# Graph layers on eight cores: Chebyshev features without the degrees, probabilities scaled on GpSimd

### What does this kernel compute?

```python
h = relu(layernorm(x))                       # layer 1: Chebyshev, K = 4
d = sum(adj, -1) ** -0.5
L = eye - d[:, None] * adj * d[None, :]
polys = [eye, L, 2*L@L - eye, ...]
x = x + sum_k (polys[k] @ h) @ weight[k] + bias

h1 = tanh(h @ enc_w + enc_b)                 # layer 2: two attentions, MLP
for a in (1, 2):
    q, k, v = tanh(h @ w + b) for each
    att = softmax(q k^T * adj - NEG * (1 - adj), axis=2)
    h_next = att @ v
x = x + mlp(concat(h2, h3))

x = x + relu(norm_adj @ (h @ kernel))        # layer 3: norm_adj from adj + eye
t = adj @ h                                  # layer 4
x = x + where(t > 0.5, t / t, 0 * t)
```

### What does the change do?

1. The features of the Chebyshev layer are normed without `d_inv` (no `scale_root` there). The highest term, fresh from the weights, is multiplied by `dinv` for the first propagation; the three lower terms are multiplied by `d_inv` in PSUM by ScalarE (`weigh_terms`), ahead of the first fold.
2. In the attention each row of `probs` is multiplied by its inverse sum on GpSimd (`scale_probs`) before it is transposed. The reciprocals go block by block. `spread_inv` and `copy_inv` go; the product with the values is copied by ScalarE (`take_attended`) instead of multiplied by VectorE.
3. The adjacency is turned through two PSUM banks instead of four, the feature turns use the other two.
4. The host lays `x` and `adj` out by partition, and the output likewise.
5. All four step lists are new, and the fillers go from 8 and 5 matmuls to 6.

```diff
-BUSY = (8, 5)
+BUSY = (6,)
 "tensor":
-  turn_a0-0 busy0-0 turn_a1-0 busy1-0 turn_a0-1 turn_a2-0 turn_a3-0 ht_cheb_0-0 turn_a1-1 turn_a2-1 cheb_weights_0-0
-  ht_cheb_1-0 turn_a3-1 cheb_weights_1-0 prop0_first-0 prop0_0-0 prop0_1-0 ht_cheb_0-1 fold0_0-0
+  ht_cheb_0-0 turn_a0-0 ht_cheb_1-0 turn_a1-0 busy0-0 cheb_weights_0-0 ht_cheb_0-1 turn_a2-0 turn_a3-0
+  cheb_weights_0-1 turn_a0-1 cheb_weights_1-0 turn_a1-1 prop0_first-0 prop0_0-0 prop0_1-0 turn_a2-1
+  fold0_0-0 turn_a3-1 fold0_1-0 ht_cheb_1-1 prop1_first-0 prop1_0-0 prop1_1-0 cheb_weights_1-1
...
 "scalar":
+  row_sum0-0 copy_a0-0 ht_cheb_0-0 row_sum1-0 copy_a1-0 row_sum2-0 ht_cheb_1-0 row_sum3-0 row_sum0-1
+  ht_cheb_0-1 copy_a2-0 copy_a3-0 row_sum1-1 weigh_terms_0-0 copy_a0-1 copy_a1-1 copy_y0_0-0
+  weigh_terms_1-0 copy_y0_1-0 row_sum2-1 row_sum3-1 copy_a2-1 ht_cheb_1-1 copy_a3-1 copy_y1_0-0
...
 "gpsimd":
+  root_cheb_0-0 root_cheb_1-0 root_cheb_0-1 roots_0-0 mask_bias0-0 root_cheb_1-1 roots_1-0 roots_0-1
...
+def low_terms(g, h):
+    return g.bank[:, 2 + h, 0:ROWS * K * C].rearrange("p (i w) -> p i w", w=K * C)[:, :, 0:(K - 1) * C]
-def ht_bank(g, l, h):
-    return g.bank[:, 2 * l + h, 0:NP]
+def ht_bank(g, h):
+    return g.bank[:, 2 + h, 0:NP]
+def adj_bank(g, i):
+    return g.bank[:, i % 2, :]
 # GpSimd
-                    pool.wait_ge(*((g.root_done, 3 * (h + 1)) if l == NORM_CHEB else (g.dinv_done, 1)))
-                    by = g.d_inv[:, r] if l == NORM_CHEB else g.dinv[:, RB:][:, r]
+                pool.wait_ge(g.dinv_done, 1)          # scale_root is left for the third layer alone
+            def scale_probs(i):
+                def f(g, a):
+                    pool.wait_ge(g.inv_done, 4 * a + i + 1)
+                    gp.tensor_scalar(g.probs[:, i, :], g.probs[:, i, :], g.inv_total[:, i:i + 1], None, ALU.mult)\
+                        .then_inc(g.scaled, 1)
 # ScalarE
+            def weigh_terms(g, h):
+                act.wait_ge(g.u_split, nth(0, h))
+                act.wait_ge(g.root_done, 3 * h + 2)
+                for i in range(ROWS):
+                    n = h * ROWS + i
+                    terms = low_terms(g, h)[:, i, :]
+                    sc.activation(terms, terms, ACT.Copy, scale=g.d_inv[:, n:n + 1]).then_inc(g.terms_done, 1)
-            def copy_inv(g, a):
-                act.wait_ge(g.inv_ready, a + 1)
-                sc.activation(g.inv_row[:], inv_bank(g, a), ACT.Copy).then_inc(g.inv_copied, 1)
+            def take_attended(h):
+                def f(g, a):
+                    act.wait_ge(g.pv_ready, nth(a, h))
+                    sc.activation((g.h2_t, g.h3_t)[a][:, cols(h)], pv_bank(g, h), ACT.Copy).then_inc(g.attended, 1)
 # VectorE
                     if p:
                         dve.wait_ge(g.fold_ready, nth(p - 1, h))
+                        dve.wait_ge(g.root_done, 3 * (h + 1))
                     else:
                         dve.wait_ge(g.cheb_ready, h + 1)
-                        dve.wait_ge(g.root_done, 3 * (h + 1))
-                    terms, d = term_bank(g, h, K - 1 - p), over_channels(g.d_square[:, r])
+                        dve.wait_ge(g.root_done, 3 * h + 1)
+                    terms, d = term_bank(g, h, K - 1 - p), over_channels((g.d_square if p else g.dinv)[:, r])
-            def invert(g, a):
-                dve.wait_ge(g.probs_done, 4 * a + 4)
-                ve.reciprocal(g.inv_total[:], g.total[:]).then_inc(g.inv_done, 1)
-            def attend(h):
-                def f(g, a):
-                    dve.wait_ge(g.pv_ready, nth(a, h))
-                    dve.wait_ge(g.inv_copied, a + 1)
-                    ve.tensor_tensor((g.h2_t, g.h3_t)[a][:, cols(h)], pv_bank(g, h), g.inv_row[:, cols(h)], ALU.mult)\
-                        .then_inc(g.attended, 1)
+            def invert(i):
+                def f(g, a):
+                    dve.wait_ge(g.probs_done, 4 * a + i + 1)
+                    ve.reciprocal(g.inv_total[:, i:i + 1], g.total[:, i:i + 1]).then_inc(g.inv_done, 1)
 # TensorE
             def turn_a(i):
                     pe.wait_ge(g.a_loaded[i], 16)
+                    if i >= 2:
+                        pe.wait_ge(g.a_low, i - 1)
             def turn_h(l):
-                    if l == NORM_CHEB:
-                        pe.wait_ge(g.a_low, h + 1)
             def cheb_weights(g, h):
-                pe.wait_ge(g.a_low, 3 + h)
             def fold(p):
                     if p == 0:
                         pe.wait_ge(weights_split, 2)
+                        pe.wait_ge(g.terms_done, ROWS * (h + 1))
             def turn_probs(i):
-                    pe.wait_ge(g.probs_done, 4 * a + i + 1)
+                    pe.wait_ge(g.scaled, 4 * a + i + 1)
-            def spread_inv(g, a):
-                pe.wait_ge(g.inv_done, a + 1)
-                pe.wait_ge(g.pt_low, 4 * a + 3)
-                for i in range(RB):
-                    mm = te.transpose(inv_bank(g, a)[:, block_cols(i)], g.inv_total[:, i:i + 1].to_broadcast([P, P]),
-                                      ident[:])
-                mm.then_inc(g.inv_ready, 1)
 # host
+def by_partition(v):
+    b, n, c = v.shape
+    return v.reshape(b, n // P, P, c).transpose(0, 2, 1, 3)
```

More of the change, by code:

```diff
@@ L43 @@
[L43 to L56, removed]
-    "scalar": """
[L58 to L72, removed]
@@ L73 @@
-    "vector": """
[L74 to L103, removed]
@@ L104 @@
-    "gpsimd": """
-        prepare_identities-0 root_cheb_0-0 root_cheb_1-0 roots_0-0 scale_cheb_0-0 roots_1-0 scale_cheb_1-0
-        roots_0-1 root_cheb_0-1 scale_cheb_0-1 root_cheb_1-1 roots_1-1 mask_bias0-0 scale_cheb_1-1
-        add_cheb_bias-0 more_roots-0 prepare_enc-0 mask_bias1-0 add_cheb_bias-1 root_enc_0-0 root_enc_1-0
-        root_enc_0-1 root_enc_1-1 split_k.1-0 split_q.1-0 mask_bias2-0 mask_bias0-1 mask_bias3-0
-        more_roots-1 mask_bias1-1 split_v.1-0 mask_bias2-1 split_q.1-1 split_k.1-1 split_v.1-1 mask_bias3-1
-        add_mlp_bias-1 add_mlp_bias-0 split_q.2-0 split_k.2-0 split_v.2-0 split_q.2-1 split_k.2-1
-        split_v.2-1 root_gcn_0-0 root_gcn_1-0 scale_gcn_0-0 scale_gcn_1-0 root_gcn_0-1 scale_gcn_0-1
-        root_gcn_1-1 scale_gcn_1-1 root_last_0-0 root_last_1-0 root_last_0-1 root_last_1-1""".split(),
+        ht_cheb_0-0 turn_a0-0 ht_cheb_1-0 turn_a1-0 busy0-0 cheb_weights_0-0 ht_cheb_0-1 turn_a2-0 turn_a3-0
@@ new lines @@
+        cheb_weights_0-1 turn_a0-1 cheb_weights_1-0 turn_a1-1 prop0_first-0 prop0_0-0 prop0_1-0 turn_a2-1
+        fold0_0-0 turn_a3-1 fold0_1-0 ht_cheb_1-1 prop1_first-0 prop1_0-0 prop1_1-0 cheb_weights_1-1
+        fold1_0-0 fold1_1-0 prop0_first-1 prop2_first-0 prop2_0-0 prop0_0-1 prop0_1-1 fold2_0-0 fold0_0-1
+        prop2_1-0 fold0_1-1 fold2_1-0 prop1_first-1 prop1_0-1 prop1_1-1 fold1_0-1 ht_enc_0-0 fold1_1-1
+        encode_0-0 prop2_first-1 ht_enc_1-0 prop2_0-1 prop2_1-1 encode_1-0 fold2_0-1 fold2_1-1 keys_0.1-0
@@ new lines @@
+        keys_1.1-0 queries_0.1-0 queries_1.1-0 values.1-0 scores0.1-0 ht_enc_0-1 ht_enc_1-1 scores1.1-0
+        encode_0-1 encode_1-1 scores2.1-0 keys_0.1-1 keys_1.1-1 scores3.1-0 queries_0.1-1 turn0.1-0
+        turn1.1-0 queries_1.1-1 values.1-1 scores0.1-1 scores1.1-1 turn2.1-0 attend_0.1-0 turn3.1-0
+        scores2.1-1 turn0.1-1 scores3.1-1 attend_1.1-0 queries_0.2-0 turn1.1-1 queries_1.2-0 keys_0.2-0
+        keys_1.2-0 turn2.1-1 attend_0.1-1 scores0.2-0 scores1.2-0 turn3.1-1 queries_0.2-1 values.2-0
@@ new lines @@
+        scores2.2-0 attend_1.1-1 turn0.2-0 keys_0.2-1 queries_1.2-1 keys_1.2-1 scores3.2-0 turn1.2-0
+        scores0.2-1 turn2.2-0 scores1.2-1 attend_0.2-0 scores2.2-1 turn3.2-0 scores3.2-1 values.2-1
+        turn0.2-1 attend_1.2-0 mlp1_first_0-0 mlp1_first_1-0 mlp1_0-0 turn1.2-1 mlp1_1-0 mlp2_0-0 turn2.2-1
+        mlp2_1-0 turn3.2-1 mlp3_0-0 mlp3_1-0 attend_0.2-1 attend_1.2-1 mlp1_first_0-1 mlp1_0-1
+        mlp1_first_1-1 mlp1_1-1 mlp2_0-1 mlp2_1-1 mlp3_0-1 prop3_first-0 mlp3_1-1 prop3_0-0 prop3_1-0
@@ new lines @@
+        fold3_0-0 fold3_1-0 prop3_first-1 prop3_0-1 prop3_1-1 fold3_0-1 fold3_1-1 prop4_first-0 prop4_0-0
+        prop4_1-0 fold4_0-0 fold4_1-0 prop4_first-1 prop4_0-1 prop4_1-1 fold4_0-1 fold4_1-1""".split(),
+    "scalar": """
+        row_sum0-0 copy_a0-0 ht_cheb_0-0 row_sum1-0 copy_a1-0 row_sum2-0 ht_cheb_1-0 row_sum3-0 row_sum0-1
+        ht_cheb_0-1 copy_a2-0 copy_a3-0 row_sum1-1 weigh_terms_0-0 copy_a0-1 copy_a1-1 copy_y0_0-0
+        weigh_terms_1-0 copy_y0_1-0 row_sum2-1 row_sum3-1 copy_a2-1 ht_cheb_1-1 copy_a3-1 copy_y1_0-0
+        copy_y1_1-0 weigh_terms_0-1 weigh_terms_1-1 copy_y2_0-0 copy_y0_0-1 copy_y0_1-1 copy_y2_1-0
+        copy_y1_0-1 copy_y1_1-1 ht_enc_0-0 ht_enc_1-0 copy_y2_0-1 copy_y2_1-1 encode_0-0 encode_1-0
+        lay_bias.1-0 keys.1-0 queries_0.1-0 round_k.1-0 round_v.1-0 queries_1.1-0 values.1-0 round_q.1-0
+        ht_enc_0-1 ht_enc_1-1 exp0.1-0 encode_0-1 encode_1-1 exp1.1-0 lay_bias.1-1 keys.1-1 exp2.1-0
```

(117 more changed lines are left out.)

29 lines of the change are left out of this document (15 added, 14 removed).

### What does the profiler show before the change?

The page is one execution under the profiler, slowest core; times in us unless marked ns, Lnnn a source line. Parts: engine busy times, 40 slices in busy tenths (PEclk is TensorE's granted clock), DMA queues, the critical chain, the costliest instruction groups (busy, mean ns, idle before and its releaser), DMA issues.

```text
span 110.0 us, 2045 instructions; the slowest of 8 cores (109.1 to 110.0 us)
## 1 busy us (share of the span) xinstructions
PE 99.8 (91%) x667; PEld 83.3 (76%) x667; DVE 80.9 (74%) x302; ACT 63.3 (58%) x149; POOL 44.1 (40%) x81
## 2 busy tenths in 40 slices
...
DMA packets 3594, 3.80 MB, mean 35 GB/s; under 512 B 2304, under 2 KB 2432, under 8 KB 3584
## 3 DMA queue, kind: packets, MB, share of 16 engines
...
...
HBM read 3.41 MB, written 0.26 MB: 33 GB/s over the span
## 4 chain that ended last, share of the span: by engine, by line
PE 64%; DVE 16%; POOL 7%; DMA 6%; ACT 2%; issue 2%; SPq 0%; DVEq 0%; POOLq 0%
PE banks_g L897 11%; PE banks_g L1044 10%; PE banks_g L1030 7%; DMA a_nat_g<-adj 6%; POOL rstd_g L386 5%; PE banks_g L1007 5%; PE banks_g L944 4%; DVE stats_g L630 3%; PE banks_g L973 3%; PE banks_g L988 2%; PE banks_g L980 2%; DVE h_nat_g L669 2%; PE banks_g L880 2%; PE banks_g L1011 2%; PE banks_g L863 2%
## 5 line engine op out<-in xcount | busy, mean ns | idle before, releaser
L386 POOL TENSOR_TENSOR rstd_g<-vareps_g,nhalf 128x2 f32<-128x2 f32 x16 | 11.1, 703 | 37.7 <-DVE vareps_g L646 37.7
L897 PE MATMUL banks_g<-at_hi_g,u_pair_g 128*128 128x256 f32 x80 | 21.0, 297 | 0.2 <-DVE u_pair_g L678 0.2
L897 PE MATMUL banks_g<-at_lo_g,u_pair_g 128*128 128x256 f32 x80 | 19.7, 281 | 0.0
L518 ACT ACTIVATE y_t_g<-banks_g 128x256 f32<-128x256 f32 x20 | 7.6, 384 | 20.4 <-PE banks_g L897 19.9
L897 PEld LDWEIGHTS banks_g<-at_hi_g,u_pair_g 128*128 128x128 f32 x80 | 15.1, 189 | 0.6 <-DVE u_pair_g L678 0.4
L897 PEld LDWEIGHTS banks_g<-at_lo_g,u_pair_g 128*128 128x128 f32 x80 | 15.1, 189 | 0.0
L748 DVE TENSOR_TENSOR banks_g<-banks_g,a_nat_g 128x512 f32<-128x512 f32 x16 | 11.1, 693 | 2.3 <-PE banks_g L1007 1.6
L568 ACT ACTIVATE probs_g<-probs_g,negmax_g 128x512 f32<-128x512 f32 x16 | 11.7, 732 | 1.5 <-DVE negmax_g L759 1.5
L767 DVE TENSOR_TENSOR pt_lo_g<-banks_g,pt_hi_g 128x512 fp32r<-128x512 f32 x16 | 10.9, 684 | 1.5 <-ACT pt_hi_g L575 1.3
L575 ACT ACTIVATE pt_hi_g<-banks_g 128x512 fp32r<-128x512 f32 x16 | 9.5, 604 | 4.1 <-PE banks_g L1030 4.0
L759 DVE CUSTOM_DVE_ANT_0 probs_g<-banks_g,gate_g 128x512 f32<-128x512 f32 x16 | 11.0, 688 | 0.4
...
## 6 DMA issues: line engine op xcount, KB each, us to landing
...
```

Source lines behind the costliest of these rows:

```text
L386: root = gp.tensor_tensor(g.rstd[:, r], g.vareps[:, r], nhalf[:, 0:ROWS], ALU.pow)
L897: mm = te.matmul(y_bank(g, h), g.u_pair[:, j, :, :].rearrange("p a c -> p (a c)"), at[:, j, cols(h)], start=(j == 0 and at is g.at_hi), st ...
```

### How long did it take before?

| | before |
|---|---|
| median of 3 runs | 111.66 us |
| the profiled execution | 111.79 us, span of its slowest core 110.0 us |
| spans of the eight cores | 109.1 to 110.0 us |
| granted TensorE clock | 0.994 to 1.0 of full speed |
| TensorE (PE) busy | 99.8 us, 91% |
| VectorE (DVE) busy | 80.9 us, 74% |
| ScalarE (ACT) busy | 63.3 us, 58% |
| GpSimd (POOL) busy | 44.1 us, 40% |
| HBM read, written | 3.41 MB, 0.26 MB |

### What did the forecast say?

TensorE was taken as the limit from about 17 to 105 us, starved before that. From 111.7 us, 2.3 us for the start and 1.8 us for transposes came off and 0.4 us latency was added: 108.0 us, range 105.8 to 110.3.

### Did it help?

Run time went up by 2.9%.

| | before | after |
|---|---|---|
| median | 112.16 us (4 runs) | 115.17 us (4 runs) |
| ratio to before | | 1.029, 95% interval 1.021 to 1.038 |
| the profiled execution | 111.79 us, span 110.0 us | 115.74 us, span 113.8 us |
| PE busy | 99.8 us, 91% | 98.5 us, 87% |
| DVE busy | 80.9 us | 79.3 us |

The changed kernel is slower by 3%. TensorE has 1.3 us less to do and still ends 3.8 us later, so the time went into waits. The ratios leave out disturbed executions, so that they are not quotients of two medians: here one of 548.25 us of the kernel before, whose others took 111.58, 111.66 and 112.65 us, and further down two of the kernel without scalings, of 110.51 and 116.43 us.

A forecast was written before the change was run, and what follows sets the result against it.

The forecast's parts named there:

- GpSimd takes 16 scalings of about 0.63 us: In the attention, GpSimd scales the probability blocks, 10 us in all, on an engine busy 4.88 of 10 us.
- The charge of 0.4 us for latency: Scaling latency between exponent and transpose, mostly hidden by the new lists, adds 0.4 us.
- The other side: In the attention, blocks wait for reciprocals and queued scalings; TensorE stalls 6.4 us, ending near 114 us; slower: chance 0.08.
- The start: Taking degrees out of the chain starts the first propagation 2 to 3 us earlier, near 16 us; counted as 2.3 us.
- The attention without the transposes: Four groups of four transposes that spread the inverse sums go, saving 1.8 us of a saturated TensorE.
- TensorE as the limit from 17 to 105 us: TensorE bounds the kernel from about 17 to 105 us, busy 10.00 of 10.00 us in mid-attention.
- off the chain: ScalarE's extra PSUM scaling of terms is four to eight short operations that do not lengthen the chain of waits.

The follow-up runs named there:

- first part alone: Kernel before with only the Chebyshev part, host layout, fillers and step lists up to the attention changed; 110.77 us, ratio 0.991.
- the fast scaling: Changed kernel with the GpSimd scaling written as two operations, multiply by the column of inverse sums, then add 0.0; 107.27 us, ratio 0.958.

### Why was the prediction wrong?

The forecast was 108.0 us (105.8 to 110.3), faster with a chance of 0.70. Measured was 115.17 us against 112.16 us, a ratio of 1.029 (1.021 to 1.038).

**The main cause.** The prediction priced one scaling of a 128 x 512 block of probabilities on GpSimd at 0.63 us; in the changed kernel it takes 1.57 us. Sixteen of them are 25.0 us instead of 10. TensorE's matmuls then wait 5.3 us for them between 40 and 90 us, and 0.7 us for a split of k, which stands on GpSimd's list behind them; GpSimd's busy time from 45 to 90 us goes from 18.1 to 36.9 us. With the same multiplication written with a second operation, adding 0.0, and everything else as in the changed kernel, one scaling took 0.69 us and the kernel 107.27 us, 0.958 (0.950 to 0.966) of before. That one argument of one instruction separates 7.9 us.

**The step that failed** was "GpSimd takes 16 scalings of about 0.63 us". The price came from the mask bias (the adjacency less 1, times a large constant), which is recorded as the same instruction on the same shape, but it adds and then multiplies: two operations. The scaling has one. The row looked like a match in engine, operation, shape and type, and the form of the instruction is not shown in it. The charge of 0.4 us for latency rested on this price, and with it that charge is right: the spans of the cores average 104.76 us with scalings of 0.69 us (four executions) and 104.33 us with none (two), 0.4 us less. The ratios of the two, 0.958 (0.950 to 0.966) and 0.955 (0.949 to 0.961), do not tell them apart. With this price true, the whole forecast holds: 107.27 us lies inside its range.

**The other side was named, with the wrong trigger.** The prediction's strongest way to a slower kernel was that transposes wait for reciprocals and queued scalings, about 0.4 us for each of 16 blocks, ending near 114 us. The waits of TensorE's matmuls for the scalings were 5.3 us in 7 places, 0.33 us for each of 16 blocks on average. The prediction laid them to the queues; they came from the duration. With the same queues and the scaling of 0.69 us these waits are gone. That the time came out near 114 us does not bear out the trigger. And 0.08 for the slower side was low for a price that no row of the same form showed.

Where the time went shows in four points of TensorE's work, in us from the start of the core's span: the first matmul for the keys, the first transpose of probabilities, the last matmul of the products with the values, and the end. Each row is the slowest core of a profiled execution; only the last is a core that kept its full clock, since the slowest had lost some:

| kernel | first keys | first transpose of probabilities | last product with the values | end |
|---|---|---|---|---|
| before | 39.0 | 46.7 | 88.8 | 110.0 |
| changed, scaling of 1.57 us | 36.9 | 46.6 | 92.7 | 113.8 |
| changed, scaling of 0.69 us | 36.1 | 45.8 | 84.1 | 105.1 |
| changed, no scaling | 36.5 | 46.2 | 84.2 | 105.2 |
| first part alone | 35.4 | 44.2 | 86.0 | 106.9 |

From the first keys to the last product it is 49.8 us before, 55.8 us in the changed kernel and 48.0 us with the fast scaling.

**The start: right in mechanism; alone it brings less at the end.** The first propagation was forecast near 16 us, from 18.6 us, and was on the chain at 16.5 us. The first keys of the attention come 2.1 us earlier in the changed kernel and 2.9 us earlier with the fast scaling, for 2.3 us in the sum. The first transpose comes no earlier than before (46.6 against 46.7 us), but the scaling is not the reason: the new list puts more keys and queries ahead of it. From the first keys to the first transpose it is 9.7 us in all three changed kernels, even with no scaling, and 7.7 us before. With the first part of the change alone, the cores at full clock had a mean span of 107.4 us against 109.6 us before, 2.2 us less, but the kernel, whose time is that of its slowest core, gained only 1.0 us (ratio 0.991, 0.987 to 0.994). There the old lists of the attention also take 0.8 us longer from the first keys to the last product, 50.6 us, at full clock.

**The attention without the transposes: right.** Four groups of transposes went, 1.8 us of TensorE. With the fast scaling, the stretch from the first keys to the last product is 1.8 us shorter than before (48.0 against 49.8 us). What the transposes give of it, and what the new lists, was not taken apart.

**TensorE as the limit from 17 to 105 us: too broad.** In the kernel before, the chain of waits leaves TensorE from 31.0 to 35.2 us, from 38.8 to 44.3 us, and for most of 90.8 to 101.5 us. No term of the sum hangs on this.

**ScalarE: the work was right, "off the chain" was not.** Eight half-width copies took 0.38 us each, for four of 0.61 us, and eight scalings of terms in PSUM 0.40 us each. ScalarE's busy time rises by 3.3 us. Two of the scalings of terms are on the chain at 18.2 us, with 0.70 us, ahead of the row sums of graph 1. The kernels with the fast scaling or with none have this work too and are 4.2 and 4.5% faster than before; what it costs them was not measured.

The Trainium skill, in "GPSIMD Engine Reference", section "Engine selection", calls one-input work on GpSimd "roughly line-rate" beside VectorE. The mask bias agrees, 0.62 us where VectorE takes 0.69 us for a product of two tensors of this shape, and so does the two-operation scaling at 0.69 us. The scaling as written, with one tensor as input as well, took 1.57 us, and with a constant in place of the column 1.49 us. There the page and the measurement differ, and the measurement decides.
